# A selective-scan and token kernel on eight cores: the order of the work beside the scan steps, the constants' loading, and the first units of softplus

## The chip, the cores and the metric

The kernel runs on the 8 cores of one Trainium2 chip, two cores to an image. The time is that of the slowest core, in device microseconds, as a median of executions.

## The reference, cut to what matters

Four images of 96 channels and 64x64 pixels go through four layers. Layer 0 is the one at issue. Its core, for windows of 8x8 pixels (L = 64 positions) with 192 inner channels, 4 directions and 16 states:

```python
x_act = silu(gamma * x_norm + beta)              # x normalised over each image's channel
xz = ln(x_act) @ in_proj_w;  xc, z = split(xz)
xc = silu(conv3x3_depthwise(xc) + conv_b)
xs = stack([x0, x1, x0 reversed, x1 reversed])   # x1: the window transposed
dts, Bs, Cs = split(xs @ x_proj_w)
delta = softplus(dts @ dt_w + dt_b)
for each position:                               # the selective scan
    h = h * exp(delta * A) + (delta * u) * B;  y = (h * C).sum(states)
y = ln(sum of the 4 directions + D * xs) * silu(z)
x = x + alpha * (x_act + y @ out_proj_w)
```

Layer 1 is a sparse 25x25 depthwise convolution, layers 2 and 3 are linear attention and a quantised feed-forward block on tokens. The change touches none of them.

## The kernel before, in words

`space_block` is layer 0; `token_block` is the rest, behind it. A core works through its image in **8 chunks** of 8 windows (T = 512 positions, the free dimension of nearly every instruction), and each chunk through **32 steps**: 4 directions k times 8 pairs of states n. One step, `main(c, s)` on each engine:

- TensorE spreads the row of C over the partitions (`c_bank`, L393), folds the weighted states of step s - 3 into `y_a` (L424, and every second step `y_b` for two steps), then spreads the row of B for the step s + 1 (`b_bank`, L410). The source of a fold is read transposed for odd k. `c_bank` waits for ScalarE's copy of the one before (`c_copied`), `b_bank` for VectorE's `drive` of the step before (`driven`).
- ScalarE computes `decay` of step s + 1 (L576, exp of delta times A, three instructions), then copies `c_bank` (`c_all`, L583).
- VectorE multiplies `drive` = `dd` times `b_bank` (L741, two instructions) and runs the scan `hs` (L754, two instructions).
- GpSimd multiplies `hs` by `c_all` (L824).

**Beside the steps** stands the rest of the layer, cut into pieces. "prep" makes the input of the next chunk: MEAN and VAR (layer norm), CONV_A and CONV_B (nine taps for 128 and 64 channels, in four parts), GATE_A and GATE_B (silu of z), PROJ (the projection to B and C, split in three bf16 parts) and RANK (the projection to `dts`). "dt" makes six units of softplus and delta times u; a unit is a matmul on TensorE, six ACTIVATEs on ScalarE and four products and sums on GpSimd (parts 0 to 3, L869 to L877), and SP then copies it by four DMAs from `stage` to `dd`. "post" is the output norm, gate and projection of the chunk before (parts JOIN, 0, 1, 2). `STEPS_OF` says for each engine after which step each piece is issued; `run` issues them in that order behind `main(c, s)`. Every engine takes its instructions strictly in order, so a piece that waits holds the next step's `main` on that engine.

Nearly all these pieces share one PSUM bank, `work`. `take_bank` makes TensorE wait before a piece until the reader of the piece before it has read: for CONV_B that is VectorE's scaling in post 1 (`post_dve` at SCALED, L782), for RANK VectorE's `rest` in PROJ (L770). CONV waits further for `pad` (VAR, GpSimd, L833), PROJ for both `xs` products of CONV_B on GpSimd (L849, L856).

**Before the first step** the pieces of chunk 0 and part of chunk 1 run one behind the other in the order of `START`. SP first issues the loads: `norm_gb`, the image in four, then 17 constants on one semaphore, `const_in`. Among them is `taps`, the conv weights for each of 97 partitions, read from one row of the source by a broadcast. On all of `const_in` wait TensorE, ScalarE (ahead of `a_neg`, L548) and VectorE (ahead of `ln_lhs`, L717). From it comes the chain `ln_lhs` (VectorE), the product of norm and in-projection (TensorE, L379), `w_aug` (VectorE, L725), from which GpSimd makes `w_tap` (L810). ScalarE writes the activated image to `acted` (which lies in `hs`); SP copies chunk 0 of it to `hprep` and all of it to `act`. MEAN of chunk 0 waits for `w_aug` and for `hprep`, and VectorE centres (L759), ScalarE squares (L608).

Of the kernel before, what the change touches and what calls it, by code (L numbers as in the profile page):

```python
# [117 lines left out]
def space_block(nc, d, image, chunks):  # L118

    with ExitStack() as ctx:  # L120
# [158 lines left out]
        def _(sp):  # L279
# [4 lines left out]
            for dst, src in ((ident[:, :], d["ident"]), (fold[:, :], d["fold"]),  # L284
                             (sel_b[:, :, :], d["sel_b"]), (w_in, d["w_in"]), (gbl[:, :], d["gbl"]),
                             (taps, d["taps"].rearrange("(o t) n -> o t n", o=1).broadcast_to([C + 1, 9, DN])),
                             (w_proj_a[:, :, :, :], d["w_proj"][0:DA]), (w_proj_b[0:DB, :, :, :], d["w_proj"][DA:DN]),
                             (w_proj_b[DB:128, :, :, :], d["w_proj"][DA:DN]),
                             (w_dt[:, :, :], d["w_dt"]), (one_row[:, :], d["one_row"]),
                             (conv_row, d["conv_row"]), (a_neg[:, :, :, :], d["a_logs"]),  # L290
                             (d_all[:, :, :], d["d_all"]), (out_gb[:, :, :], d["out_gb"]), (w_out[:, :, :], d["w_out"]),
                             (alpha[:, :], d["alpha"].broadcast_to([C, 1]))):
# [1212 lines left out]
```

## Time and profile before

| | us |
|---|---|
| median of 3 runs | 1691.99 (1691.73 to 1713.97) |
| the profiled execution | 1693.6 |
| its span, core 2, the slowest | 1691.7 (others from 1683.9) |
| first to last `drive` of core 2 | 107.8 to 1492.8 |
| VectorE busy | 1410.0 (83%) |
| TensorE busy | 1291.2 (76%) |
| GpSimd busy | 1277.9 (76%) |
| ScalarE busy | 1006.4 (59%) |
| mean granted clock of TensorE, core 2 | 0.847 |

The span is from the first to the last instruction of a core. Busy shares are means over a start of some 108 us, a scan block of 1390 us and a token block of 195 us, with different limits; the views by stretch and in order of time separate them. In the trace PE is TensorE, DVE VectorE, ACT ScalarE, POOL GpSimd.

### The profile page before, as it was taken

What the parts mean: (1) busy time and instruction counts of PE and PEld (TensorE: products, weight loads), DVE (VectorE), ACT (ScalarE), POOL (GpSimd) and SP (SyncE); (2) the same over time, 40 slices, a digit from 0 to 9 for tenths busy, and PEclk for the clock granted to TensorE, in tenths of its full rate; (3) what the DMA queues carried; (4) which work ended last, traced back from release to release, by engine and by line L of the source; (5) the groups of instructions that cost most, each with busy time, mean ns of one, the idle gap of its engine ahead of it and who ended that gap; (6) DMA issues with size and microseconds to landing.
All of it is one profiled execution on the core that took longest, in us unless ns stands there. A gap on an engine that the chain in (4) does not pass through costs nothing. (4 is left out here: it accounts for less than half of the span.)

```text
span 1691.7 us, 12357 instructions; the slowest of 8 cores (1683.9 to 1691.7 us)
## 1 busy us (share of the span) xinstructions
PE 1291.2 (76%) x3330; PEld 312.3 (18%) x3330; DVE 1410.0 (83%) x1258; ACT 1006.4 (59%) x1703; POOL 1277.9 (76%) x581
## 2 busy tenths in 40 slices
PE   0757868787887889787978886878696877773986
PEld 0211111121121112111211121112111111110432
DVE  1049999979997999799979997999989999943374
ACT  2356665756675757575757665766666565421584
POOL 1359888969896998799879988898879898731352
PEclk9958979887888888898979797979797988775997
DMA  4022112211212121212121121121211221102000
GB/s 122 20 64 45 31 30 59 50 26 30 64 25 50 30 64 26 50 25 57 37 50 26 38 51 30 25 57 32 50 25 30 60 50 25 26 5 53 1 1 19
DMA packets 28639, 65.91 MB, mean 39 GB/s; under 512 B 7701, under 2 KB 12153, under 8 KB 28442
## 3 DMA queue, kind: packets, MB, share of 16 engines
q1 hardware_dynamic: 28570, 65.13, 16.7%
q8 instruction: 27, 0.44, 0.1%
q14 instruction: 42, 0.34, 0.1%
HBM read 8.81 MB, written 2.55 MB: 7 GB/s over the span
## 5 line engine op out<-in xcount | busy, mean ns | idle before, releaser
L824 POOL TENSOR_TENSOR hs<-hs,c_all 128x1536 f32<-128x1536 f32 x256 | 884.4, 3455 | 205.9 <-DVE hs L754 146.9
L754 DVE TENSOR_TENSOR_SCAN hs<-decay,drive 128x1024 f32<-128x1024 f32 (+1 forms) x512 | 867.4, 1734 | 0.0
L576 ACT ACTIVATE decay<-dd,a_neg 128x504 f32<-128x504 f32 x768 | 492.4, 704 | 362.7 <-DVE hs L754 291.0
L741 DVE TENSOR_TENSOR drive<-dd,b_bank 128x1024 f32<-128x1024 f32 (+1 forms) x512 | 461.2, 945 | 84.6 <-PE b_bank L410 72.7
L424 PE MATMUL y_a<-hs,fold 128*64 128x512 f32 x1024 | 429.1, 924 | 1.4 <-ACT y L662 0.8
L424 PE MATMUL y_b<-hs,fold 128*64 128x512 f32 x512 | 216.4, 932 | 0.0
L410 PE MATMUL b_bank<-rows,sel_b 96*128 96x512 bf16 x256 | 108.6, 424 | 122.4 <-DVE drive L741 121.0
L583 ACT ACTIVATE c_all<-c_bank 128x512 f32<-128x512 f32 x256 | 148.1, 579 | 87.1 <-PE c_bank L393 86.8
L465 PE MATMUL work<-pad,w_tap 97*128 97x512 f32 x270 | 143.1, 662 | 56.0 <-DVE y L782 51.9
L393 PE MATMUL c_bank<-rows,sel_b 96*128 96x512 bf16 x256 | 112.2, 438 | 82.5 <-ACT c_all L583 81.7
L410 PEld LDWEIGHTS b_bank<-rows,sel_b 96*128 96x128 bf16 x256 | 24.9, 97 | 478.1 <-DVE drive L741 308.6
L424 PEld LDWEIGHTS y_a<-hs,fold 128*64 128x64 f32 x1024 | 56.6, 151 | 126.8 <-issue 116.1
L465 PEld LDWEIGHTS work<-pad,w_tap 97*128 97x128 f32 x270 | 54.6, 209 | 111.0 <-DVE y L782 54.0
L495 PE MATMUL work<-dts,w_dt 32*128 32x512 f32 (+1 forms) x96 | 63.7, 747 | 12.7 <-ACT sig L597 10.6
L424 PEld LDWEIGHTS y_b<-hs,fold 128*64 128x64 f32 x512 | 45.7, 172 | 148.2 <-issue 147.9
L869 POOL TENSOR_TENSOR low<-low,ex 128x512 f32<-128x512 f32 x48 | 61.0, 1271 | 6.1 <-ACT low L653 6.1
L393 PEld LDWEIGHTS c_bank<-rows,sel_b 96*128 96x128 bf16 x256 | 25.5, 100 | 212.9 <-ACT c_all L583 117.0
L877 POOL TENSOR_TENSOR stage<-stage,xs 128x512 f32<-128x512 f32 x48 | 61.3, 1277 | 0.2
L874 POOL TENSOR_TENSOR stage<-stage,low 128x512 f32<-128x512 f32 x48 | 61.3, 1277 | 0.2
L871 POOL TENSOR_TENSOR stage<-lg,stage 128x512 f32<-128x512 f32 x48 | 61.1, 1273 | 0.0
L1340 POOL TENSOR_TENSOR xa<-xa,tok_rs 96x512 f32<-96x512 f32 x16 | 20.8, 1298 | 44.7 <-ACT tok_rs L1269 44.7
L1336 POOL TENSOR_TENSOR x<-xf,tok_rs 96x512 fp8e5<-96x512 f32 x12 | 15.8, 1313 | 49.2 <-ACT tok_rs L1269 49.2
(177 smaller groups left out, 1130.6 us busy)
## 6 DMA issues: line engine op xcount, KB each, us to landing
dd<-stage SPq DMA_DIRECT2D x192, 256.0 KB, 4.4
rows<-parts SPq DMA_DIRECT2D x96, 32.0 KB, 1.9
image<-in_x SPq DMA_DIRECT2D x4, 384.0 KB, 6.4
act_scratch<-hs SPq DMA_DIRECT2D x1, 1536.0 KB, 8.9
hact<-act_scratch SPq DMA_DIRECT2D x8, 192.0 KB, 2.5
hprep<-act_scratch SPq DMA_DIRECT2D x7, 192.0 KB, 2.4
strips<-field_scratch SPq DMA_DIRECT2D x4, 286.0 KB, 4.9
tokens_out<-tok_out SPq DMA_DIRECT2D x4, 192.0 KB, 2.1
```

Source lines behind the costliest of these rows:

```text
L393: pe.matmul(c_bank[:, :], sel_b[:, NPAIRS + n, :], rows[:, k, :], start=True, stop=True).then_inc(c_ready, 1)
L410: pe.matmul(b_bank[:, :], sel_b[:, n, :], rows[:, k, :], start=True, stop=True).then_inc(b_ready, 1)
L424: return pe.matmul(dst, fold[:, :], src, start=s < 1 + (t == TILES - 1), stop=t < TILES - 1 and s == NS - 1, skip_group_check=True)
L465: i = pe.matmul(bank[:, :], w_tap[:, t, m, :], pad[:, :, m // 3:m // 3 + PS, m % 3:m % 3 + PS], start=m == 0, stop=m == 8)
L495: pe.matmul(work[:, :], w_dt[ranks, v, :], dts[ranks, :], start=True, stop=True).then_inc(dt_full, 1)
L576: i = act.activation(dst[:, :, lo:hi], src[:, :, lo:hi], ACT.Exp, scale=a_neg[:, k, t, n:n + 1])
L583: act.activation(c_all[:, at(c, NS, s) % CRING, :], c_bank[:, :], ACT.Copy).then_inc(c_copied, 1)
L741: dve.tensor_tensor(drive[:, tiles, :], dd[:, place_no(c, k) % PLACES, tiles, 1, :], b_bank[:, :].rearrange("p (o t) -> p o t", o=1).broad ...
L754: dve.tensor_tensor_scan(dst, dec, drv, 0.0, ALU.mult, ALU.add).then_inc(scan_done, 1)
L824: pool.tensor_tensor(r, r, c_all[:, at(c, NS, s) % CRING, :].rearrange("p (o t) -> p o t", o=1).broadcast_to([128, TILES, T]), ALU.mult).t ...
L874: pool.tensor_tensor(tile[:, 0, :], tile[:, 0, :], low[:, n % 2, :], ALU.add).then_inc(dt_pool, 1)
L877: pool.tensor_tensor(tile[:, 1, :], tile[:, 0, :], xs[:, c % 2, 2 if kind else k % 2, :], ALU.mult).then_inc(dt_pool, 1)
```

## The change

It does four things, all in `space_block` and in the host's layout of the inputs.

- **Order.** The numbers of the pieces and most of their places in `STEPS_OF` change (below). GATE_A and GATE_B go behind RANK and the first two units, on every engine; CONV_B, MEAN and VAR go one step later, PROJ, RANK and the units 0 and 1 one step earlier (on TensorE, ScalarE and, for the units, GpSimd); post 1 goes one step earlier on ScalarE, VectorE and GpSimd. In step 3 TensorE takes the taps ahead of JOIN. `START` is reordered likewise.
- **Constants.** Two groups, two semaphores: `const_first` (gbl, ident, w_in, taps, conv_row, issued first) and `const_in` (the other 12). `taps` and `alpha` come ready copied for every partition from the host, with no broadcast read. The sums of the skip weights move behind MEAN.
- **Activations.** MEAN of chunk 0 and its centring read `acted`; the copy to `hprep` goes.
- **First units.** The four operations of the units 0 and 1 of chunk 0 run on VectorE.

```diff
-MEAN, VAR, CONV_A, CONV_B, GATE_A, GATE_B, PROJ, RANK = range(8)
+MEAN, VAR, CONV_A, CONV_B, PROJ, RANK, GATE_A, GATE_B = range(8)
...
     "tensor": {
-        ("dt", 2): (0,), ("post", JOIN): (3,), ("prep", CONV_A): (1, 2, 3, 4), ("dt", 3): (5,), ("post", 0): (6,),
-        ("dt", 4): (8,), ("post", 1): (10,), ("prep", CONV_B): (11, 12, 13, 14), ("dt", 5): (15,),
-        ("prep", GATE_A): (16,), ("prep", GATE_B): (17,), ("prep", PROJ): (19,), ("prep", RANK): (21,), ("dt", 0): (22,),
-        ("dt", 1): (24,), ("prep", MEAN): (26,), ("prep", VAR): (28,), ("post", 2): (30,),
+        ("dt", 2): (0,), ("prep", CONV_A): (1, 2, 3, 4), ("post", JOIN): (3,), ("dt", 3): (5,), ("post", 0): (6,),
+        ("dt", 4): (8,), ("post", 1): (10,), ("prep", CONV_B): (12, 13, 14, 15), ("dt", 5): (16,),
+        ("prep", PROJ): (18,), ("prep", RANK): (20,), ("dt", 0): (21,), ("dt", 1): (23,),
+        ("prep", GATE_A): (25,), ("prep", GATE_B): (26,), ("prep", MEAN): (27,), ("prep", VAR): (29,), ("post", 2): (30,),
     },
     "scalar": {
         ("dt", 2): (1,), ("post", JOIN): (2, 3), ("prep", CONV_A): (5,), ("dt", 3): (6,), ("post", 0): (8,),
-        ("dt", 4): (9,), ("post", 1): (11, 13), ("prep", CONV_B): (15,), ("dt", 5): (16,),
-        ("prep", GATE_A): (17,), ("prep", GATE_B): (18,), ("prep", PROJ): (20, 21), ("prep", RANK): (22,), ("dt", 0): (23,),
-        ("dt", 1): (25,), ("prep", MEAN): (28,), ("prep", VAR): (29,),
+        ("dt", 4): (9,), ("post", 1): (10, 12), ("prep", CONV_B): (16,), ("dt", 5): (17,),
+        ("prep", PROJ): (19, 20), ("prep", RANK): (21,), ("dt", 0): (22,), ("dt", 1): (24,),
+        ("prep", GATE_A): (26,), ("prep", GATE_B): (27,), ("prep", MEAN): (29,), ("prep", VAR): (30,),
     },
     "vector": {
-        ("post", 0): (7,), ("post", 1): (12,), ("prep", PROJ): (20,), ("prep", MEAN): (27,), ("post", 2): (31,),
+        ("dt", 0): (None,), ("dt", 1): (None,), ("post", 0): (7,), ("post", 1): (11,), ("prep", PROJ): (20,),
+        ("prep", MEAN): (28,), ("post", 2): (31,),
     },
     "gpsimd": {
         ("dt", 2): (2, 2, 3, 4), ("prep", CONV_A): (6, 6), ("dt", 3): (7, 7, 8, 9), ("dt", 4): (10, 10, 11, 12),
-        ("post", 1): (14, 15), ("prep", CONV_B): (16, 16), ("dt", 5): (17, 17, 18, 19), ("prep", GATE_A): (18,),
-        ("prep", GATE_B): (20,), ("prep", PROJ): (22,), ("dt", 0): (24, 24, 25, 26), ("dt", 1): (26, 26, 27, 28),
-        ("prep", VAR): (30,),
+        ("post", 1): (13, 14), ("prep", CONV_B): (17, 17), ("dt", 5): (18, 18, 19, 20),
+        ("prep", PROJ): (22,), ("dt", 0): (23, 23, 24, 25), ("dt", 1): (25, 25, 26, 27), ("prep", GATE_A): (28,),
+        ("prep", GATE_B): (29,), ("prep", VAR): (31,),
     },
...
-START = [("prep", 0, n) for n in range(USES)] + [("dt", 0, 0), ("dt", 0, 1), ("prep", 1, MEAN), ("prep", 1, VAR)]
+START = [("prep", 0, n) for n in (MEAN, VAR, CONV_A, CONV_B, PROJ, RANK)] + [("dt", 0, 0), ("dt", 0, 1)] + [
+    ("prep", 0, GATE_A), ("prep", 0, GATE_B), ("prep", 1, MEAN), ("prep", 1, VAR)]
...
+            for dst, src in ((gbl[:, :], d["gbl"]), (ident[:, :], d["ident"]), (w_in, d["w_in"]), (taps, d["taps"]),
+                             (conv_row, d["conv_row"])):
+                sp.dma_start(dst, src).then_inc(const_first, 16)
...
-            sp.wait_ge(acted_done, 1)
-            load_prep(0)
...
-            pe.wait_ge(const_in, 16 * NCONST)
+            pe.wait_ge(const_first, 16 * NFIRST)
             pe.wait_ge(setup_dve, 5)
-            pe.matmul(work[0:C + 1, 0:2 * DN], ln_lhs, w_in, start=True, stop=True).then_inc(setup_pe, 1)
-            pe.wait_ge(setup_dve, 9)
+            pe.matmul(y_a[0:C + 1, 0:2 * DN], ln_lhs, w_in, start=True, stop=True).then_inc(setup_pe, 1)
...
-                    pe.wait_ge(prep_loaded, 16 * (c + 1))
-                    i = pe.matmul(work[0:C, :], mean_c[:, :], hprep[:, :], start=True, stop=True)
+                    pe.wait_ge(*((prep_loaded, 16 * c) if c else (acted_done, 1)))
+                    i = pe.matmul(work[0:C, :], mean_c[:, :], hprep[:, :] if c else acted[:, 0, :], start=True, stop=True)
...
+                    if not (c or which):
+                        pe.wait_ge(const_in, 16 * NCONST)
...
-            dve.wait_ge(const_in, 16 * NCONST)
+            dve.wait_ge(const_first, 16 * NFIRST)
...
+            def first_units(n):
+
+                k, kind = DELTAS[n]
+                tile = stage[:, n % STAGES, :, :]
+                done = lambda i: dve.wait_ge(dt_pool, at(0, NV * DT_POOL, DT_POOL * n + i))
+                dve.wait_ge(prep_pool, POOL_LOW)
+                dve.wait_ge(dt_act, DT_ACT * (n + 1))
+                if n:
+                    done(0)
+                dve.tensor_tensor(low[:, n % 2, :], low[:, n % 2, :], ex[:, :], ALU.add).then_inc(dt_pool, 1)
+                dve.tensor_tensor(tile[:, 0, :], lg[:, :], tile[:, 0, :], ALU.add).then_inc(dt_pool, 1)
+                done(DT_SUM)
+                dve.tensor_tensor(tile[:, 0, :], tile[:, 0, :], low[:, n % 2, :], ALU.add).then_inc(dt_pool, 1)
+                done(DT_DELTA)
+                dve.tensor_tensor(tile[:, 1, :], tile[:, 0, :], xs[:, 0, 2 if kind else k % 2, :], ALU.mult).then_inc(dt_pool, 1)
...
-        "taps": f(f(L0_conv_conv_w).reshape(DN, 9).T),
+        "taps": f(np.repeat(f(L0_conv_conv_w).reshape(DN, 9).T[None], C + 1, 0)),
```

ScalarE's wait for `const_in` ahead of `a_neg` stays where it was.

## Rows read from the trace of the kernel before

Rows in order of time begin with the start in us and the duration in us of what stands in the row; the brackets at the end hold the engine's idle time in front of it and its releaser. Rows by stretch give, after the length, the busy time and count of PE, PEld, DVE, ACT and POOL, the granted clock, the share of the 16 DMA engines and GB/s.

**Rows 1.** Busy times by stretch: chunks 0 and 3, core 2.

```profile
107.78:274.30 166.52, 126.18 (x327) 28.73 (x327) 162.09 (x131) 109.29 (x188) 145.59 (x63) 0.86 0.18 40
...
626.88:803.50 176.62, 142.71 (x364) 31.80 (x364) 165.26 (x136) 114.44 (x197) 151.72 (x66) 0.87 0.18 41
```

**Rows 2.** VectorE in order of time, step 12 of chunk 3.

```profile
688.93 1.79 DVE L741 TENSOR_TENSOR drive<-dd,b_bank 128x1024 f32<-128x1024 f32 x2
...
693.95 1.37 DVE L782 SCALAR_TENSOR_TENSOR y<-y,out_gb,work 128x512 f32<-128x512 f32 x2
703.79 1.83 DVE L741 TENSOR_TENSOR drive<-dd,b_bank 128x1024 f32<-128x1024 f32 x2 [8.47 <-PE b_bank L410]
```

**Rows 3.** The page's costliest groups: VectorE's drive.

```profile
L741 DVE TENSOR_TENSOR drive<-dd,b_bank 128x1024 f32<-128x1024 f32 (+1 forms) x512 | 461.2, 945 | 84.6 <-PE b_bank L410 72.7
```

**Rows 4.** TensorE in order of time, steps 12 to 14 of chunk 3.

```profile
695.38 3.78 PE L465 MATMUL work<-pad,w_tap 97*128 97x512 f32 x4 [9.22 <-DVE y L782]
...
703.59 1.88 PE L465 MATMUL work<-pad,w_tap 97*128 97x512 f32 x4
...
710.43 0.38 PE L393 MATMUL c_bank<-rows,sel_b 96*128 96x512 bf16 x1
...
714.54 0.39 PE L410 MATMUL b_bank<-rows,sel_b 96*128 96x512 bf16 x1
```

**Rows 5.** TensorE, step 10 of chunk 3: second matmuls of post 1.

```profile
681.93 1.12 PE L512 MATMUL work<-pre,mean_d 64*128 64x512 f32 x2
```

**Rows 6.** GpSimd in order of time, step 17 of chunk 3.

```profile
729.96 1.30 POOL L856 TENSOR_TENSOR xs<-pre,sig 64x512 f32<-64x512 f32 x1
```

**Rows 7.** TensorE, steps 19 to 21 of chunk 3: PROJ and RANK.

```profile
737.24 1.06 PE L482 MATMUL work<-xs,w_proj_a 128*32 128x512 f32 x8
...
742.98 1.08 PE L424 MATMUL y_a<-hs,fold 128*64 128x512 f32 x4
...
748.09 1.94 PE L482 MATMUL work<-xs,w_proj_a 128*32 128x512 f32 x8
```

**Rows 8.** Busy times by stretch, while RANK runs.

```profile
748.00:751.80 3.80, 3.80 (x17) 0.40 (x16) 3.80 (x3) 1.11 (x3) 3.80 (x2) 0.50 0.74 147
```

**Rows 9.** TensorE in order of time, step 27 of chunk 3.

```profile
777.71 0.61 PE L393 MATMUL c_bank<-rows,sel_b 96*128 96x512 bf16 x1 [3.56 <-ACT c_all L583]
...
782.15 0.61 PE L410 MATMUL b_bank<-rows,sel_b 96*128 96x512 bf16 x1
```

**Rows 10.** ScalarE in order of time, step 31 of chunk 3.

```profile
801.24 1.93 ACT L576 ACTIVATE decay<-dd,a_neg 128x504 f32<-128x504 f32 x3 [5.85 <-DMA dd<-stage]
```

**Rows 11.** All engines in order of time, after the constants' landing.

```profile
42.00 0.28 ACT L548 ACTIVATE a_neg<-a_neg 128x96 f32<-128x96 f32 x1 [19.36 <-DMA alpha<-in_alpha]
...
44.78 5.32 POOL L810 TENSOR_TENSOR w_tap<-w_aug,dd 97x1152 f32<-97x1152 f32 x3 [37.27 <-DVE w_aug L725]
...
47.53 0.63 ACT L608 ACTIVATE lg<-hprep 96x512 f32<-96x512 f32 x1 [4.93 <-DVE hprep L759]
```

**Rows 12.** Busy times by stretch: image, constants, the token block's constants.

```profile
5.00:9.00 4.00, 0.00 (x0) 0.00 (x0) 2.56 (x4) 0.00 (x0) 2.45 (x2) 1.00 0.96 246
13.00:17.00 4.00, 0.00 (x0) 0.00 (x0) 0.63 (x4) 3.96 (x5) 0.00 (x0) 1.00 0.06 26
1541.00:1543.00 2.00, 0.00 (x0) 0.00 (x0) 1.80 (x7) 0.00 (x0) 0.00 (x0) 0.50 0.07 22
```

**Rows 13.** DMA issues: the tap table and w_v.

```profile
dd<-in_taps SPq DMA_DIRECT2D x1, 654.8 KB
...
w_v<-in_w_v SPq DMA_DIRECT2D x1, 72.8 KB
```

**Rows 14.** All engines in order of time, before the first step.

```profile
95.18 0.68 DVE L759 TENSOR_TENSOR hprep<-hprep,work 96x512 f32<-96x512 f32 x1 [12.82 <-PE work L452]
...
99.41 1.26 POOL L877 TENSOR_TENSOR stage<-stage,xs 128x512 f32<-128x512 f32 x1
...
107.67 3.74 ACT L576 ACTIVATE decay<-dd,a_neg 128x504 f32<-128x504 f32 x6 [5.44 <-DMA dd<-stage]
```

More of the change, by code:

```diff
@@ L250, in bank_of @@
         def bank_of(c, n):
-            return c_bank if c == 0 and n in (CONV_B, GATE_B, RANK) else work
+            return c_bank if c == 0 and n in (CONV_B, RANK) else work
         def unit_ready(e, c, k):
@@ L283, in _ @@
                              d["x"][c:c + LOAD].rearrange("n c t -> c n t")).then_inc(image_in[c // LOAD], 16)
[L284 to L292, printed above, removed]
+            for dst, src in ((gbl[:, :], d["gbl"]), (ident[:, :], d["ident"]), (w_in, d["w_in"]), (taps, d["taps"]),
+                             (conv_row, d["conv_row"])):
+                sp.dma_start(dst, src).then_inc(const_first, 16)
+            for dst, src in ((w_proj_a[:, :, :, :], d["w_proj"][0:DA]), (w_proj_b[0:DB, :, :, :], d["w_proj"][DA:DN]),
+                             (w_proj_b[DB:128, :, :, :], d["w_proj"][DA:DN]), (one_row[:, :], d["one_row"]),
+                             (w_dt[:, :, :], d["w_dt"]), (a_neg[:, :, :, :], d["a_logs"]), (sel_b[:, :, :], d["sel_b"]),
+                             (fold[:, :], d["fold"]), (d_all[:, :, :], d["d_all"]), (out_gb[:, :, :], d["out_gb"]),
+                             (w_out[:, :, :], d["w_out"]), (alpha[:, :], d["alpha"])):
                 sp.dma_start(dst, src).then_inc(const_in, 16)
@@ L389, in main @@
                 if not (c or s):
+                    pe.wait_ge(setup_dve, 9)
                     choose_b(0, 0)
@@ L587, in silu @@
                 t, m = i % 2, DB if i == 3 else DA
-                bank = bank_of(c, CONV_A + i)
-                act.wait_ge(prep_full, at(c, USES, CONV_A + i + 1))
+                n = (CONV_A, CONV_B, GATE_A, GATE_B)[i]
+                bank = bank_of(c, n)
+                act.wait_ge(prep_full, at(c, USES, n + 1))
                 if i >= 2:
@@ L614, in prep @@
                 elif n in (CONV_A, CONV_B, GATE_A, GATE_B):
-                    silu(c, n - CONV_A)
+                    silu(c, n - CONV_A if n <= CONV_B else 2 + n - GATE_A)
                 elif n == PROJ and part == 0:
@@ L758, in prep @@
                     dve.wait_ge(prep_full, at(c, USES, MEAN + 1))
-                    dve.tensor_tensor(cent[:, :], hprep[:, :], work[0:C, :], ALU.subtract).then_inc(prep_dve, 1)
+                    dve.tensor_tensor(cent[:, :], hprep[:, :] if c else acted[:, 0, :], work[0:C, :],
+                                      ALU.subtract).then_inc(prep_dve, 1)
+                    if c == 0:
+                        sum_skips()
                 else:
@@ L791, in work_part @@
                     prep(c, n)
+                elif what == "dt":
+                    first_units(n)
                 else:
@@ L862, in work_part @@
                     pool.tensor_tensor(parts[:, 2, :], rest[:, :], parts[:, 1, :], ALU.subtract).then_inc(prep_pool, 1)
-                elif what == "dt":
+                elif what == "dt" and (c or n >= 2):
                     done = lambda i: pool.wait_ge(dt_pool, at(c, NV * DT_POOL, DT_POOL * n + i))
@@ L874, in work_part @@
                         pool.tensor_tensor(tile[:, 0, :], tile[:, 0, :], low[:, n % 2, :], ALU.add).then_inc(dt_pool, 1)
-                    else:
+                    elif part == 3:
                         done(DT_DELTA)
@@ L878, in work_part @@
                                            ALU.mult).then_inc(dt_pool, 1)
-                else:
+                elif what == "post":
                     j, m = part, (DA, DB)[part]
```

39 lines of the change are left out of this document (21 added, 18 removed).

## The prediction

> **What bounds the kernel now.** The spans of the eight cores lie between 1683.9 and 1691.7 us; the slowest, core 2, is read. Three views in this order: the stretches, chunk by chunk; the groups with the releaser of their idle time; the instructions of VectorE and TensorE around the longest wait.
>
> The scan block is 8 chunks of 32 steps, from 107.8 to about 1496.7 us. In a middle chunk (chunk 3) VectorE is busy for 165.3 us of 176.6. Chunk 0, with no post work beside it, idles 4.4 us [rows 1]. VectorE is the bound, with 11 us of stall in each of chunks 1 to 6. The six together last from 274.3 to 1332.8 us: 176.4 each. An undisturbed step is 5.02 us, from 688.93 to the 693.95 at which VectorE turns to the work beside it [rows 2]. The group of `drive` names who causes the stall: 72.7 us of its idle time, 24 waits, ended by TensorE's `b_bank`, the longest 8.47 us in chunk 3 [rows 2, 3].
>
> That one repeats in six chunks, at step 12. After step 11 TensorE comes to the first taps of CONV_B, which reuse `work` and wait for VectorE's scaling of post 1 (L782), and that stands behind step 12. So TensorE idles 9.22 us, takes the taps at half clock (3.78 us for four; 1.88 once warm), then c_bank, the folds of step 9 and only then the `b_bank` of step 13 [rows 4]. Half clock is here a granted clock near 0.5, 1.2 GHz in place of 2.4. VectorE idles 8.47 us [rows 2].
>
> **Part 1: the order beside the steps.** VectorE's post 1 goes from step 12 to 11, ScalarE's root in front of it from 11 to 10, CONV_B on TensorE from 11-14 to 12-15. Now VectorE's scaling is done when step 12 begins, and TensorE asks for it only after issuing `b_bank` of step 13. The root must be there 5.02 us into step 11: post 1's matmuls in step 10 (from 678.90) end 4.15 us into it [rows 5], two ACTIVATEs of about 0.65 us follow, 5.5 in all, that is 0.5 us into step 11. Gain 8.47 us a chunk. The 1.37 us of scaling stay.
>
> Do the taps now push a `b_bank` over the edge? Warm, two taps take 1.88 us, so three 2.8; from c_bank to `b_bank` with the folds of k=1 between are 4.1 us where a step folds y_b too (every second one) [rows 4], and 2.03 less where it doesn't. From 1.85 us into step 13 (`drive` done): 0.2 + 1.75 + 4.1 puts `b_bank` of 15 at 2.9 into step 14; 0.2 + 2.6 + 2.3 gives 3.0 into 15; 0.2 + 1.75 + 4.1 gives 4.0 into 16, done 4.4, before 5.02. Nothing; if a TensorE term is 10% short, up to 1.3.
>
> What is late next is PROJ, moved from 19 to 18 while GpSimd's two products `xs` go from 16 to 17. GpSimd ended them 1.2 us into step 18 (which began at 730.05; 729.96 + 1.30); now 1.2 us into 19 [rows 6]. TensorE reaches PROJ about 2 us into 18, waits 4 us, and after such a gap runs it at 1.2 GHz, not 2.4: 3.7 us as at 748.09, where the granted clock is 0.50 after 3.50 us of idling, not the 2.0 of 737.24, where it is 1.00 (two groups of matmuls, one is shown) [rows 7, 8]. 1.25 + 3.7 + 0.35 (c_bank) + 1.0 (fold) + 0.4 (b_bank) = 6.7 into step 19: **1.7 us** stall, between 0 (warm) and 3.9 (GpSimd 2 us behind). Behind PROJ are queued c_bank of 19, hence ScalarE's copy and GpSimd's product of 19.
>
> RANK, from 21 to 20, waits for VectorE's `rest` after step 20: done 5.68 into a step of 5.60, plus 3.7 at half clock, 1.8 for c_bank, fold and b_bank: 5.6 into step 21, **0.6 us** (0 to 1.7).
>
> Step 27 has a stall now: ScalarE waits for GpSimd's sum before the second unit of `dt`, TensorE idles 3.56 us for the copy of c_bank, restarts at half clock, and `b_bank` comes 6.35 us into the step (from 775.80) [rows 9]. All of this moves one step ahead; in place of the skip product and the k=3 folds come those of k=2, 1.08 warm [rows 7], twice that at half clock: after 1.9, c_bank 0.5, y_a 1.9, y_b 1.4 (the clock returning), b_bank 0.4, 6.1: stall **1.1 us** (1 to 2). The gates in 25 and 26 fill time in which TensorE waited; ScalarE takes their 2.4 us each after the copies, and `b_bank` of 28 lands 4.1 us into 27 (bound 0.9). The second unit of `dt` is ready a step earlier, so the 5.85 us for which ScalarE waits for its landing in step 31 [rows 10] go, with the 0.5 us they cost VectorE in the next step 0. JOIN behind three taps is 2.6 us later; ScalarE then restarts 2.3 us into step 4, `decay` is due at 1.8 into 5: nothing.
>
> Sum: 165.2 busy + 1.7 + 0.6 + 1.1 = **168.6** for 176.4: six times 7.8 = 46.8. Chunk 0: 162.1 + 3.4 = 165.5 for 166.5, 1.0. Chunk 7 and the token block, 200 us, do not change.
>
> **Part 2: constants in two groups, ready-made copies.** All constants are in at 42.00, and nothing starts earlier [rows 11]. From 13 us to the landing the queues trickle: 26 GB/s at a DMA share of 0.06, one engine of 16, where the image before ran at 246 [rows 12]. 655 KB [rows 13] of taps at 26 GB/s is 26 us: it is the tap table, and the later transfers each leave their last share behind it. The table is now 97 real rows in place of 97 readings of one. That does not spread it: `w_v`, 97 rows too, without any repetition in its source [rows 13], went at 22 GB/s and a share of 0.07 [rows 12]. So the first group (table and conv_row behind it) lands 1.7 us earlier than the table did (fold and sel_b, 416 KB, no longer in front; 416/246), near 38 us, and the whole set again at 42.
>
> By the Trainium skill (DMA: Bandwidth & Descriptors, "Why a DMA increments its semaphore by 16 and not by 1") the engines of a copy are the largest number up to 16 that divides the slowest dimension on both sides; 97 gives one engine with either source. The share of 0.06 and that of `w_v` agree.
>
> What is gained is the order behind it. Before: ln_lhs, product, w_aug, mean, centring, square: 42.00 to 47.53 [rows 11]. Now mean waits for neither w_aug nor the copy to `hprep`: 38 + 4.9 = 42.9. But ScalarE still sits at the wait for the whole set ahead of `a_neg` (two of 0.28): 42.65. The later, 42.8, counts: **4.7 us** (3 to 5.5). GpSimd's w_tap (5.32 + 0.72), from 40.7, ends at 46.8, `pad` is due at 47.0: hidden by 0.2 us.
>
> **Part 3: the first units on VectorE.** Four operations of GpSimd, 89.41 to 94.58, become four of VectorE; it shows none with both inputs in SBUF of this shape, the nearest is its subtraction at 0.68: 2.8 with gaps. The second unit's ScalarE part begins 1.1 us earlier and the unit is ready 3.5 us earlier (100.67 to 97.2) [rows 14]. But the gates now stand behind the units, ahead of the mean of chunk 1, on one bank: 94.3 (end of unit 2 on ScalarE), gate A to 96.7, gate B's product after A's second reading 95.4 to 97.5, its reading to 98.6, mean, centring, square to 102.1, variance to 104.1, two ACTIVATEs to 105.5, and then the first `decay`, which was at 107.67 [rows 14] (matmuls of 2.02 us as at the mean of chunk 0, activations of 0.63). **2.2 us** (0 to 3.5, where the landing would bind).
>
> **Sum:** 46.8 + 1.0 + 4.7 + 2.2 = 54.7; span 1691.7 - 54.7 = 1637.0. The profiled execution took 1693.6, 1.9 beside its span, and the median of the runs is 1692.0; so 1637.3, rounded **1637**.
>
> **Rivals.** (A) The ready-made table spreads over 16 engines. For it: every table of 96 or 128 rows does. Against: `w_v`. Then 2.07 MB at 246 GB/s are in by 20 us, ScalarE's activations and table load set the end (22.6), the square is at 23.4: 19.4 us more, **1618**. (B) The stall turns into others: GpSimd has lost the pause in step 12 in which it caught up (151.7 busy of 176.6 us [rows 1], now of 169) and is 2 us behind; PROJ costs 3.9, RANK 1.7, taps 1.3, steps 26 and 27 1.9: 8.8, a chunk of 174.0, chunk 0 4.4 longer: 14.4 - 4.4 + 6.9 gained, **1675**. The 2% is lost from 6.4 us of new stall a chunk. (C) Slower: PROJ at 18 and RANK at 20 are each the pattern of CONV_B at 11, TensorE asking for a buffer whose reader is late, with c_bank and b_bank queued behind. At that row's price, 8.47 each, a chunk is 165.2 + 16.9 + 1.1 = 183.2, six are 40.8 longer, chunk 0 13.6; less 6.9: **1739**. The change stops paying at 5.1 us each and is slower by 2% from 7.5. Against: the folds there are of k=2, 1.08 us in place of 2.03 [rows 7], and the awaited work ends before or at the step's edge. (D) The change does not do what it says: ScalarE's wait for the root runs past 5 us into step 11 and the stall only moves; 4.5 us of margin speak against it, it is within (B).
>
> **Chances.** Forecast 0.70, A 0.08, B 0.17 with D, C 0.05. The forecast's own spread is 1620 to 1660: lower ends of the unknown stalls 1.1 a chunk (six times 2.3 less), upper 6.5. Range 1612 to 1664, which takes in A and leaves most of B and all of C out. A measurement here tells 2%, that is 1658: faster 0.82, same 0.13, slower 0.05.
>
> **What would show it.** Right: step 12 of 5.0 us and step 11 of 6.3; `drive`'s idle time for `b_bank` down from 72.7 us to about 25, in steps 19, 21 and 26; one DMA engine busy until 37 us, `a_neg` at 42; the first square near 42.8; the first `drive` near 100. Wrong: idle time of more than 4 us before `b_bank` in any step, `decay` waiting for `dd` landings at step 23, or `a_neg` near 23 us.

## Result and the profile after

The changed kernel takes 1651.2 us (median; 1649.5 to 1662.8), the kernel before 1700.2 in the same comparison. The ratio, 0.975 with a 95% interval of 0.970 to 0.980, leaves disturbed executions out; that is why it is nearer to one than the quotient of the medians. The profiled execution took 1652.7 us, its slowest core, core 5, 1650.9.

The means over the eight cores, from the start of each step's first `drive`:

| | before | after | forecast |
|---|---|---|---|
| first square (ScalarE) | 47.7 | 42.7 | 42.8 |
| first `drive` | 106.9 | 99.5 | near 100 |
| chunk 0 | 166.3 | 167.7 | 165.5 |
| chunks 1 to 6, each | 176.2 | 170.4 | 168.6 |
| chunk 7 | 158.5 | 158.0 | unchanged |
| last `drive` to the end | 198.1 | 197.0 | unchanged |

The difference: 7.4 in the start, -1.4 in chunk 0, six times 5.8 and 1.6 at the end, 42.5 us; forecast were 54.7. Chunks 1 to 6 by step: how far the mean of a step is over 5.02 us (the steps left out are at 5.02 or 5.04; step 31 with post 2 is 0.64 over in both):

| step | before | after | what it is |
|---|---|---|---|
| 0 | 0.30 | 0 | `b_bank` late behind ScalarE's wait for `dd` [rows 10], mostly in chunks 1 and 3 |
| 2 | 0 | 1.07 | new |
| 7 | 1.17 | 1.17 | VectorE's own work, post 0 |
| 11, 12 | 0 and 9.82 | 1.29 and 0 | post 1's scaling; before also the stall |
| 14 | 1.11 | 0 | |
| 19 | 0 | 2.14 | new, PROJ |
| 20 | 0.58 | 0.61 | own work, `rest` |
| 21 | 0 | 0.91 | new, RANK |
| 26, 27 | 0 and 1.88 | 1.42 and 0 | the stall ahead of the gates; before with the mean in it |
| 28 | 0 | 0.48 | own work, mean |

Busy times of core 5 by stretch, chunks 0 and 3; the columns are those of [rows 1]:

```profile
101.24:269.36 168.12, 135.38 (x335) 30.12 (x336) 162.30 (x130) 111.06 (x191) 145.65 (x63) 0.81 0.18 41
612.02:782.02 170.00, 143.17 (x366) 30.81 (x364) 165.22 (x137) 113.59 (x196) 151.72 (x67) 0.89 0.19 42
```

In chunk 3 VectorE is as busy as in [rows 1], 165.2 us, in a chunk that is 6.6 us shorter. The page's group of `drive` answers to [rows 3]: 84.6 us of idle time, 72.7 of them for `b_bank`, have become 41.9, all for `b_bank`.

```profile
L746 DVE TENSOR_TENSOR drive<-dd,b_bank 128x1024 f32<-128x1024 f32 (+1 forms) x512 | 461.6, 946 | 41.9 <-PE b_bank L409 41.9
```

VectorE in order of time, core 5: steps 11 and 12 of chunk 3, then the `drive` that begins steps 20, 22 and 27 of chunk 3 and step 3 of chunk 4. The bracket is idle time, so what the step before lost:

```profile
673.43 1.37 DVE L790 SCALAR_TENSOR_TENSOR y<-y,out_gb,work 128x512 f32<-128x512 f32 x2
674.72 1.82 DVE L746 TENSOR_TENSOR drive<-dd,b_bank 128x1024 f32<-128x1024 f32 x2
676.45 3.38 DVE L759 TENSOR_TENSOR_SCAN hs<-decay,drive 128x1024 f32<-128x1024 f32 x2
679.76 1.20 DVE L746 TENSOR_TENSOR drive<-dd,b_bank 128x1024 f32<-128x1024 f32 x1
...
716.57 1.83 DVE L746 TENSOR_TENSOR drive<-dd,b_bank 128x1024 f32<-128x1024 f32 x2 [1.62 <-PE b_bank L409]
...
728.86 1.23 DVE L746 TENSOR_TENSOR drive<-dd,b_bank 128x1024 f32<-128x1024 f32 x1 [1.55 <-PE b_bank L409]
...
755.67 1.83 DVE L746 TENSOR_TENSOR drive<-dd,b_bank 128x1024 f32<-128x1024 f32 x2 [1.61 <-PE b_bank L409]
...
799.02 1.23 DVE L746 TENSOR_TENSOR drive<-dd,b_bank 128x1024 f32<-128x1024 f32 x1 [1.86 <-PE b_bank L409]
```

Behind the scaling there is no pause where [rows 2] have 8.47 us. Of the four new ones the first three were forecast, the last was not. TensorE in order of time, the same core: the taps of CONV_B in steps 12 and 14, PROJ, RANK, the copy's wait in step 26, and CONV_A's taps in step 1 of chunk 3 and of chunk 4:

```profile
620.60 1.99 PE L464 MATMUL work<-pad,w_tap 97*128 97x512 f32 x4 [1.30 <-ACT stage L648]
...
676.82 1.88 PE L464 MATMUL work<-pad,w_tap 97*128 97x512 f32 x4
...
687.90 2.78 PE L464 MATMUL work<-pad,w_tap 97*128 97x512 f32 x6
...
711.19 1.94 PE L483 MATMUL work<-xs,w_proj_a 128*32 128x512 f32 x8 [3.96 <-POOL xs L882]
713.06 1.83 PE L487 MATMUL work<-xs,w_proj_b 64*32 64x512 f32 x8
714.81 0.39 PE L392 MATMUL c_bank<-rows,sel_b 96*128 96x512 bf16 x1
715.13 1.08 PE L423 MATMUL y_a<-hs,fold 128*64 128x512 f32 x4
...
722.34 1.94 PE L483 MATMUL work<-xs,w_proj_a 128*32 128x512 f32 x8 [3.40 <-DVE yln L778]
...
750.87 0.61 PE L392 MATMUL c_bank<-rows,sel_b 96*128 96x512 bf16 x1 [2.59 <-ACT c_all L584]
...
790.60 3.78 PE L464 MATMUL work<-pad,w_tap 97*128 97x512 f32 x4 [1.31 <-ACT stage L648]
...
886.87 0.61 PE L392 MATMUL c_bank<-rows,sel_b 96*128 96x512 bf16 x1
887.41 1.71 PE L423 MATMUL y_a<-hs,fold 128*64 128x512 f32 x4
```

The taps of CONV_B run at once and warm, 1.88 us for four, where [rows 4] have 9.22 us of waiting and 3.78. PROJ waits 3.96 us for GpSimd's `xs` and RANK 3.40 us for VectorE's `rest`, each then slow as in [rows 7]. The last two rows are behind the PROJ of chunk 4: there `c_bank` and the fold are slow too (0.61 and 1.71 for 0.39 and 1.08), and the stall is 2.6 us, not 1.6. In step 1 the same pause of 1.3 us stands ahead of the same four taps, and they take 1.99 us in chunk 3 and 3.78 in chunk 4. The granted clock, third column from the end, is the difference (stretches of core 5: taps of step 1 in chunks 3 and 4, then PROJ):

```profile
620.60:622.50 1.90, 1.90 (x5) 0.77 (x5) 1.90 (x3) 1.84 (x4) 0.32 (x2) 1.00 0.45 132
790.60:794.20 3.60, 3.60 (x5) 1.33 (x5) 3.60 (x5) 3.54 (x7) 2.04 (x2) 0.50 0.26 79
711.20:714.80 3.60, 3.60 (x16) 0.39 (x16) 3.60 (x3) 0.71 (x2) 3.60 (x2) 0.53 0.00 0
```

In the kernel before, core 2, the same taps came without a pause, 3.54 us into step 1 of chunk 4 (which began at 808.58):

```profile
812.12 1.98 PE L465 MATMUL work<-pad,w_tap 97*128 97x512 f32 x4
```

The start, all engines in order of time, answers to [rows 11]: first group 39.04 (38.1 in the mean of the cores), `a_neg` 42.64 (the wait for the whole set), square 43.60, 0.36 us behind the second `a_neg` and held by VectorE's centring, `pad` right behind GpSimd's addition for `w_tap`.

```profile
39.04 0.27 DVE L719 TENSOR_SCALAR stage<-ident,gbl 96x96 f32<-96x96 f32 x1 [22.98 <-DMA stage<-in_conv_row]
...
42.64 0.28 ACT L549 ACTIVATE a_neg<-a_neg 128x96 f32<-128x96 f32 x1 [19.03 <-DMA alpha<-in_alpha]
...
43.60 0.63 ACT L610 ACTIVATE lg<-hprep 96x512 f32<-96x512 f32 x1 [0.36 <-DVE hprep L764]
...
47.24 0.72 POOL L841 TENSOR_TENSOR w_tap<-w_tap,stage 1x256 f32<-1x256 f32 x1
48.04 1.26 POOL L859 TENSOR_TENSOR pad<-hprep,lg 96x512 f32<-96x512 f32 x1
```

The first step, VectorE in order of time, where [rows 14] have the end of the start before:

```profile
101.24 1.83 DVE L746 TENSOR_TENSOR drive<-dd,b_bank 128x1024 f32<-128x1024 f32 x2 [3.36 <-PE b_bank L409]
103.91 3.40 DVE L759 TENSOR_TENSOR_SCAN hs<-decay,drive 128x1024 f32<-128x1024 f32 x2 [0.85 <-ACT decay L577]
```

### The profile page after: what moved, and what is told of

Read it like the earlier page. It is cut to its first block and busy times, and to the rows that moved or that the text cites. A ratio compares the mean times of both kernels' runs of the same rounds, so it can differ in the third digit from the quotient of the medians.

```text
span 1650.9 us, 12404 instructions; the slowest of 8 cores (1636.7 to 1650.9 us)
## 1 busy us (share of the span) xinstructions
PE 1298.6 (79%) x3330; PEld 308.8 (19%) x3330; DVE 1417.0 (86%) x1266; ACT 1005.2 (61%) x1703; POOL 1268.7 (77%) x573
## 5 line engine op out<-in xcount | busy, mean ns | idle before, releaser
L746 DVE TENSOR_TENSOR drive<-dd,b_bank 128x1024 f32<-128x1024 f32 (+1 forms) x512 | 461.6, 946 | 41.9 <-PE b_bank L409 41.9
L584 ACT ACTIVATE c_all<-c_bank 128x512 f32<-128x512 f32 x256 | 147.6, 577 | 43.0 <-PE c_bank L392 42.9
L483 PE MATMUL work<-xs,w_proj_a 128*32 128x512 f32 x120 | 28.3, 1032 | 56.4 <-POOL xs L882 32.6
L496 PE MATMUL work<-dts,w_dt 32*128 32x512 f32 (+1 forms) x96 | 58.5, 691 | 9.8 <-ACT sig L599 7.4
```

What stands on the lines that cost most here:

```text
L496: pe.matmul(work[:, :], w_dt[ranks, v, :], dts[ranks, :], start=True, stop=True).then_inc(dt_full, 1)
L584: act.activation(c_all[:, at(c, NS, s) % CRING, :], c_bank[:, :], ACT.Copy).then_inc(c_copied, 1)
L746: dve.tensor_tensor(drive[:, tiles, :], dd[:, place_no(c, k) % PLACES, tiles, 1, :], b_bank[:, :].rearrange("p (o t) -> p o t", o=1).broad ...
```

## Experiments

Times "first drive", "chunk" (mean of 1 to 6) and excess of a step are means over the eight cores of the profiled execution, as in the tables above. "Step 26" is its excess over 5.02 us.

### The order alone, and the start alone

The first kernel is the one before with the new order of the pieces, the second the one before with the two groups of constants, the ready-made copies, the mean of chunk 0 from `acted` and the first units on VectorE.

```diff
# order alone: from the kernel before
-    ("prep", CONV_B): (11, 12, 13, 14) ... ("prep", PROJ): (19,), ("prep", RANK): (21,)
+    ("prep", CONV_B): (12, 13, 14, 15) ... ("prep", PROJ): (18,), ("prep", RANK): (20,)
# start alone: from the kernel before
-    17 constants on const_in, taps and alpha by broadcast
+    5 on const_first, 12 on const_in, taps and alpha in full
+    vector: ("dt", 0): (None,), ("dt", 1): (None,)
```

> The kernel before with the new order of the pieces (STEPS_OF, START) alone; constants, activations and first units as before. Theory (the order removes the stall at CONV_B and costs new ones at PROJ, RANK and the second unit of dt): the last drive minus the first falls by as much as in the changed kernel, by some 33 to 40 us on each core, the first drive stays within 2 us of the 106 to 108 us of before; in all 0.977 to 0.981 of the kernel before, some 1658 us. Rival (the gain comes in good part from the start): 0.99 or more.

> The changed kernel with the order of the kernel before: constants in two groups, mean from the activations, first units on VectorE. Theory: the start is shorter by what the setup chain gives, 4 to 5 us, and by the units' 3.5 us, which here count fully, because the gates are ahead of the units again: 7 to 9 us, 0.995; step 12 is again 14.9 us long. Rival (the replicated table or the shorter start matter more): 0.990 or less.

Order alone: 1655.3 us, ratio 0.980 (0.976 to 0.984); first drive 107.5, chunk 170.3, and the steps of the changed kernel: 0.80 at 2, 2.08 at 19, 1.04 at 21, 1.46 at 26. Start alone: 1685.0 us, ratio 0.997 (0.995 to 0.999); first drive 99.3, chunk 176.3 with the 9.82 at step 12. The two ratios multiply to 0.977, the changed kernel has 0.975. In the mean span of the cores the order alone gives 37.8 us and the start alone 6.9, the changed kernel 42.5. So most of the gain is the order's, and the parts touch in one place: chunk 0 takes 165.5 us with the order alone, 166.2 with the start alone and 167.7 with both. The last experiment looks at that.

### PROJ, RANK and two units back to their old steps

```diff
-    tensor: PROJ (18,), RANK (20,), dt 0 (21,), dt 1 (23,);  scalar: (19, 20), (21,), (22,), (24,)
+    tensor: PROJ (19,), RANK (21,), dt 0 (22,), dt 1 (24,);  scalar: (20, 21), (22,), (23,), (25,)
-    gpsimd: dt 0 (23, 23, 24, 25), dt 1 (25, 25, 26, 27)
+    gpsimd: dt 0 (24, 24, 25, 26), dt 1 (26, 26, 27, 28)
```

> The changed kernel with PROJ, RANK and the units 0 and 1 at their steps of before (19, 21, 22, 24 on TensorE); CONV_B, post 1, gates, MEAN and VAR stay at the new steps. Theory (PROJ at 18 waits for GpSimd's products, RANK at 20 for VectorE's remainder): the stalls of steps 19 and 21, together 3.4 us a chunk, go, and a chunk takes 167 to 168 us; in seven chunks 18 to 24 us, some 1630 us, 0.963 of before. Against it stands that the second unit lands a step later, which cost 0.5 us. Rival (the stalls only move, as the bank chain is one step shorter to the gates at 25): a chunk of 170 to 172, 0.975 as the changed kernel.

1640.7 us, ratio 0.970 (0.968 to 0.971); chunk 169.0. The excess at 19 and 21 is gone: the moves of PROJ and RANK cost the 3.05 us of the two steps. But step 26 rose from 1.42 to 3.87, so of these moves only 0.6 us a chunk came back. The chunk is 1.4 us shorter because step 2 fell as well, from 1.07 to 0.29: its pause of 1.3 us is still there in most chunks, but half clock follows it less often, and no run shows why. Where that comes from shows in three views of core 4, chunk 3 (step 26 begins at 738.00): GpSimd's second sum of unit 0, ScalarE's first reading of unit 1, gate A on TensorE.

```profile
738.47 1.26 POOL L898 TENSOR_TENSOR stage<-lg,stage 128x512 f32<-128x512 f32 x1
```
```profile
739.81 0.60 ACT L647 ACTIVATE ex<-work 128x512 f32<-128x512 f32 x1 [3.81 <-issue]
```
```profile
740.95 2.07 PE L472 MATMUL work<-pad,w_aug 97*128 97x512 f32 x2 [5.48 <-ACT stage L648]
```

In the code ScalarE's unit 1 waits for this sum (`dt_pool` at DT_SUM). It ends at 739.73, ScalarE starts at 739.81 after 3.81 us of idling, and TensorE waits 5.48 us for ScalarE to have read the bank, with c_bank, the folds and `b_bank` behind it. The profile names no releaser for ScalarE's wait; the next experiments tell it.

### The gates a step later

```diff
-    tensor: GATE_A (25,), GATE_B (26,), MEAN (27,);  scalar: GATE_A (26,), GATE_B (27,)
+    tensor: GATE_A (26,), GATE_B (27,), MEAN (28,);  scalar: GATE_A (27,), GATE_B (28,)
```

Made on the variant before this one; and once more with the split tap table below.

> The variant with PROJ, RANK and the two dt units at the steps of the kernel before (measured: chunks of 169.0 us, one stall left, 3.87 us at step 26, 1640.7 us), and now the gates and the mean also one step later, as before: GATE_A 26, GATE_B 27, MEAN 28 on TensorE, GATE_A 27 and GATE_B 28 on ScalarE. VAR stays. Theory (that stall is TensorE standing at GATE_A in step 25 until ScalarE has read the bank, which waits for GpSimd's sum; a step later the bank is free in time): the 3.87 us fall to between 1 and 2, at step 27 where the kernel before has 1.9, chunks of 166.3 to 167.3, 1624 to 1630 us, ratio 0.960 to 0.963. Rival (the chain gates, mean, variance is now too tight, as VAR stays at 29): a new stall of 2 to 4 us at steps 28 to 30, chunks of 169 or more, 1640.

> The previous variant (order of PROJ, RANK, units, gates and mean as in the kernel before, post 1, its root, the convolution's taps and xs as changed) with the tap table's transfer issued as 96 rows and 1 row. Theory (the start and the chunks are independent sums): the first drive at 80 as in the changed kernel with the split table, the chunks as in the previous run, 19 to 21 us less than that run, about 1605, ratio 0.949. Rival (the start brings the cores' transfers into one another or the order's slack is used up): less than 15 us of the 19.4 arrive.

1649.7 us, ratio 0.974 (0.971 to 0.977), chunk 170.0. The theory fell. Step 26 is at 5.02, but step 27 is 2.39 over and step 28 2.19, of which the mean's own work is about 0.5 (0.48 in the changed kernel). Step 27 has the old wait. TensorE, core 7, steps 27 and 28 of chunk 3 (748.78 and 756.44 in this profile):

```profile
751.35 0.61 PE L392 MATMUL c_bank<-rows,sel_b 96*128 96x512 bf16 x1 [2.89 <-ACT c_all L584]
751.88 1.97 PE L430 MATMUL y_b<-xs,skip_b 64*64 64x512 f32 x2
753.78 2.08 PE L423 MATMUL y_a<-hs,fold 128*64 128x512 f32 x4
755.79 0.61 PE L409 MATMUL b_bank<-rows,sel_b 96*128 96x512 bf16 x1
```

ScalarE is as late as before, and now TensorE stands at c_bank behind its copy; that costs 2.39 us in place of 3.87. Step 28 is the rival's tight chain of gates and mean: TensorE now takes the mean in step 28, behind gate B, and VectorE's centring, which stayed at step 28, waits for it:

```profile
763.21 0.68 DVE L764 TENSOR_TENSOR hprep<-hprep,work 96x512 f32<-96x512 f32 x1 [1.65 <-PE work L451]
```

So moving TensorE's pieces moved the wait by a step and added a second one of 1.7 us; step 2 rose from 0.29 to 1.05 as well. The cause was left where it was.

With the split table: 1636.2 us, ratio 0.966 (0.961 to 0.971), chunk 169.8, first drive 80.5, which is 19.0 earlier. By the medians that is 13.5 us less, by the mean span of the profiled executions 22.0. Its four executions lie between 1626.7 and 1644.4, so this run doesn't decide between the expected 19 to 21 and the rival's less than 15.

### GpSimd's parts of these units a step earlier

On the variant with PROJ and RANK at their old steps; the second kernel has the split table too.

```diff
-    gpsimd: dt 0 (24, 24, 25, 26), dt 1 (26, 26, 27, 28)
+    gpsimd: dt 0 (23, 23, 24, 25), dt 1 (25, 25, 26, 27)
```

> The variant with PROJ, RANK and the first two dt units at the steps of the kernel before on TensorE and ScalarE (measured: chunks of 169.0 us, one large stall, 3.87 us at step 26), with one more edit: GpSimd's parts of these two units one step earlier, dt 0 at (23, 23, 24, 25) and dt 1 at (25, 25, 26, 27), where the changed kernel has them. Theory (the stall at step 26 starts with GpSimd: its product of unit 0 ends 1.7 us into step 26, ScalarE waits for it from 3.0 us into step 25 with the first reading of unit 1, and TensorE stands at gate A behind that reading; in the slot before, the product ends near 1.2 us into step 25): the stall at 26 falls to between 0 and 1 us, chunks of 165.2 to 166.3 us, 1613 to 1622 us, ratio 0.953 to 0.959. Rival (ScalarE's reading is bound by something else, its own decay activations): step 26 keeps more than 2 us of its stall, 1630 or more. Second rival (GpSimd then waits for ScalarE's logarithm and its products for the folds come late): drive waits grow at steps 24 and 25.

> The previous variant with the tap table's transfer issued as 96 rows and 1 row. Theory: start and chunks add, 19.5 us less than the previous run, 1594 to 1603 us, ratio 0.942 to 0.948. Rival (a part of the start's gain is given back later): less than 15 us.

1622.9 us, ratio 0.960 (0.958 to 0.961); chunk 166.15; step 26 0.09, step 27 0.28. ScalarE and then TensorE of core 0, the same place as above (step 25 begins at 726.72):

```profile
729.60 0.58 ACT L647 ACTIVATE ex<-work 128x512 f32<-128x512 f32 x1
```
```profile
730.72 1.16 PE L472 MATMUL work<-pad,w_aug 97*128 97x512 f32 x2 [1.54 <-ACT stage L648]
```

ScalarE no longer waits, gate A waits 1.54 us in place of 5.48 and runs near full clock. That shows the cause of the stall at 26: one slot on GpSimd. With the split table 1605.1 us, ratio 0.949 (0.947 to 0.951), first drive 79.6, chunk 166.2: 17.8 us less in the medians, 19.3 at the first drive and 19.4 in the mean span of the profiled executions. Start and chunks add, as expected, though the medians show 1.7 us less than 19.5; the rival's "less than 15" is out.

### The third unit on ScalarE a step earlier

First on the changed kernel, then on the fastest variant.

```diff
-    scalar: ("dt", 2): (1,)
+    scalar: ("dt", 2): (0,)
```

> The changed kernel with ScalarE's part of the third dt unit in step 0 instead of step 1, one number of the table. Theory (the stall at step 2, 1.9 us in about every second chunk, begins in step 1: TensorE has caught up, comes to the first taps of CONV_A 2.24 us into the step and waits until 3.5 for ScalarE to have read the bank; the pause is followed in some chunks by the half clock, and b_bank of step 2 comes late): with the reading in step 0 TensorE doesn't wait, step 2 is 5.02 us in all chunks, chunks shorter by 1.07 us, about 1644 to 1647 us, ratio 0.971 to 0.974. Rival (the pause is only a sign and the clock falls for the two matmuls of 97 rows anyway): step 2 stays at 6.95 in every second chunk. Second rival (the unit's activations now stand ahead of the decay of step 1): VectorE waits for decay at steps 1 and 2.

> The same edit on the fastest variant so far (1605.1 us: PROJ, RANK and the first units as in the kernel before, GpSimd's parts one step earlier, tap table in two copies), whose step 2 is 0.85 us over 5.02 in the mean. Theory: step 2 at 5.02, chunks of 165.3 us for 166.2, 1600 us, ratio 0.945 to 0.947. Rivals as in the run on the changed kernel: no difference, or new waits for decay at steps 1 and 2, 1605 to 1610.

On the changed kernel 1639.8 us, ratio 0.968 (0.965 to 0.972): step 2 is at 5.02 in every chunk but chunk 1 (5.24 to 5.42), the chunk 169.0. Step 19 also fell, from 2.14 to 1.70, so the gain is 1.46 us a chunk, more than the 1.07 expected. TensorE, core 5, step 1 of chunk 3, has no pause and the warm 1.88 us:

```profile
612.87 1.88 PE L464 MATMUL work<-pad,w_tap 97*128 97x512 f32 x4
```

On the fastest variant 1597.9 us, ratio 0.944 (0.939 to 0.949), chunk 165.4, which is nearly VectorE's busy time. `drive` waits for `b_bank` 9.9 us in that whole execution. Of all the versions run this is the best.

### The tap table as 96 rows and 1 row

In the changed kernel, then in the kernel before, where the source stays one row that is read again for each partition.

```diff
-    (taps, d["taps"])
+    (taps[0:C], d["taps"][0:C]), (taps[C:C + 1], d["taps"][C:C + 1])
# kernel before: both parts still broadcast reads of one row, [C, 9, DN] and [1, 9, DN]
```

> The changed kernel with the load of the tap table in two DMAs, of 96 rows and of 1 row. Theory (a table of 97 rows goes through one DMA engine for 26 us, one of 96 rows through sixteen): all constants are in near 20 us, ScalarE's activations and its table load (to 23 us) set the end, the first square is near 24 us in place of 43.6, and the kernel gains 18 to 20 us more: 1631 us, 0.964 of before. Rival (it is the number of bytes or the small rows of the later constants that take the time): less than 3 us more.

> The kernel before, where the tap table is read by all 97 rows from one copy of it in memory, with that one copy into SBUF issued as two: 96 rows and 1 row, both still reading the single copy. Theory (the row count of 97 puts the whole transfer on one DMA engine, whether or not its source is repeated): the constants are in 18 to 20 us earlier, first square near 28 us instead of 47.7, first drive near 88, ratio 0.988 to 0.990, chunks unchanged at 176.2. Rival (the repeated read of one source is what holds it on one engine, and the ready-made table helped by being real rows): DMA share stays at 0.06 until 42 us, square at 47.7, 1692, ratio 1.00.

Changed kernel: 1630.7 us, ratio 0.964 (0.962 to 0.965), first drive 80.1 for 99.5, chunks alike (170.5). Kernel before: 1673.6 us, ratio 0.990 (0.985 to 0.995), first drive 86.0 for 106.9, first square 25.9 for 47.7. Stretches in the order of [rows 12], changed kernel with the split on core 5, then the kernel before with it on core 1:

```profile
13.00:17.00 4.00, 1.33 (x2) 0.64 (x3) 0.87 (x6) 3.96 (x5) 0.00 (x0) 1.00 1.06 254
```
```profile
13.00:17.00 4.00, 0.00 (x0) 0.00 (x0) 1.51 (x6) 2.96 (x4) 0.00 (x0) 1.00 1.02 212
```

254 and 212 GB/s at a share of 1, where [rows 12] have 26 at 0.06. Other transfers run beside the table; its own 97 packets of 6912 bytes can be told apart in the traces of the slowest cores. They run one behind the other from 11.5 to 38.5 us in the kernel before and from 11.5 to 38.4 in the changed one, about 0.28 us each; with the split they run from 9.8 to 14.2 in the changed kernel and from 12.0 to 17.2 in the one before. Since the repeated read of a single row spread as well once it was 96 rows, the row count decides, not the repetition. The `a_neg` and the square of the changed kernel with it are where rival (A) put them, 22.6 and 23.4:

```profile
22.82 0.28 ACT L550 ACTIVATE a_neg<-a_neg 128x96 f32<-128x96 f32 x1
...
23.44 0.63 ACT L611 ACTIVATE lg<-hprep 96x512 f32<-96x512 f32 x1
```

By the Trainium skill (DMA: Bandwidth & Descriptors, "Why a DMA increments its semaphore by 16 and not by 1") a copy uses the largest number of engines up to 16 that divides the slowest dimension on both sides, which for 97 rows is one and for 96 sixteen. Both runs agree with it: 27 us for the table in one piece, 4.4 and 5.2 us in two.

### The first units back on GpSimd

```diff
-    vector: ("dt", 0): (None,), ("dt", 1): (None,)     # ahead of the first step, chunk 0
+    gpsimd: the four parts of both units, as in all other chunks
```

> The changed kernel with the softplus parts of the first two units of chunk 0 back on GpSimd (four operations), all else as changed. Theory (the units are ready earlier on VectorE, but the gates and the second chunk's mean chain behind them on ScalarE bind the first step, so the move gives 2.2 of its 3.5 us): the first drive starts 2 to 3 us later than in the changed kernel (mean over the cores 99.5, so 101.5 to 102.5), square to first drive 58.5 to 59.5 us instead of 56.8, chunks of 170.4 as before, 1653.5 us, a ratio to the kernel before of 0.977. Rival (the landing of the unit binds, nothing behind it): 3.5 us or more, first drive at 103 or later, 1655. Second rival (the units were covered anyway): no change, first drive 99.5, 1651.

1650.5 us, ratio 0.977 (0.972 to 0.981): by the medians no difference from the changed kernel. In the profile the first drive is at 102.6 for 99.5, 3.1 later, but step 0 is 5.17 for 5.98 and chunk 0 165.4 for 167.7. VectorE of core 4 there:

```profile
103.93 1.83 DVE L746 TENSOR_TENSOR drive<-dd,b_bank 128x1024 f32<-128x1024 f32 x2 [6.63 <-DMA dd<-stage]
```

With the units on GpSimd the landing of `dd` ends the start. With them on VectorE `b_bank` behind the gates, the mean and the variance does, and `decay` comes 0.85 us after that. The 2.3 us that remain at the second step were the forecast. 1.5 of them go in chunk 0's steps 6, 19, 21 and 26, which are longer in the changed kernel by 0.18, 0.09, 0.89 and 0.42. Steps 21 and 26 of chunk 0 are also long with the split table (1.16 and 1.54 over, first drive at 80.1) and short with the order alone (0.55 and 1.19), so this goes with the units on VectorE, whenever the first step begins. In the long ones TensorE is at half clock behind RANK (`c_bank` 0.61 us for 0.39); why it is so there more often was not found.

## Why the prediction came out as it did

The sign and the size class were right; 1651 lies inside the range, 14 us above the 1637. Most of the miss is one term, the new stalls in a chunk, and one of these stalls the prediction put at nothing. Point by point:

- **The stall at step 12.** Right in cause, place and size: step 12 at 5.0, step 11 at 6.3, taps warm in 12 to 15. The order alone gives most of the gain. The sum also takes away the 1.11 us that step 14 had over, without naming it; it went. JOIN behind the taps cost nothing, steps 3 to 5 are at 5.02.
- **PROJ at 19, RANK at 21, gates at 26.** Right in place and mechanism, too small in size: 1.7, 0.6 and 1.1 were forecast, 2.14, 0.91 and 1.42 measured. The working let the clock come back behind the delayed piece, 6.7 us for step 19. That is what chunk 3 shows (6.71), but in half of the chunks c_bank and the fold stay at 1.2 GHz too and the step takes 7.6 to 7.9. The clock after a pause had two outcomes, and the sum took the cheaper one.
- **Step 2, the term that was missing.** The prediction followed JOIN behind CONV_A's taps, but not the taps themselves. Before, TensorE came to them at 3.54 us into step 1, because the wait for `dd` in step 31 had made it late, and the bank had just been read. The prediction booked the end of that wait as a gain of 0.5 us in step 0; it was 0.30. TensorE without the delay comes at 2.24, waits 1.3 us, and 1.9 us are lost in about every second chunk, 1.07 in the mean. One edit on ScalarE removed the pause and the stall, so this is shown.
- **The chunk's sum.** This is the step of the prediction that failed: "165.2 busy + 1.7 + 0.6 + 1.1 = 168.6". Stalls of 5.5 us in place of 3.4 make 170.4: step 2 has 1.07 us of the difference, the other three together 1.07. In the means over the cores a chunk gained 5.8 us where 7.8 were forecast, over six chunks 11.9 us less, and chunk 0 lost 2.4 against its forecast; the start gave 0.5 and the end 1.6 more than forecast, which leaves the 12.2 by which 42.5 falls short of 54.7. The other 1.7 of the 14 us are the slowest core, which fell by 40.8 us and not by the mean's 42.5. Of the 1.6 at the end, 0.4 are step 0 of chunk 7; the rest has no cause shown, and it made the miss smaller.
- **`drive`'s idle time.** Forecast about 25 us, measured 41.9, for the same reason.
- **Chunk 0.** Forecast 1.0 shorter, measured 1.4 longer: 0.8 is `decay`, which the prediction had as the end of the start and which the first `drive` no longer waits for; the rest are the same stalls at their longer form.
- **Constants.** Right that the table stays at one engine's rate to the end, and right in size, 5.0 us gained for the 4.7 forecast. Of the two chains the mean's is the later on every core, not `a_neg`: ScalarE idles 0.29 to 0.79 us between `a_neg` and the square. The prediction has 42.9 for the one and 42.65 for the other and goes on with 42.8. Its 1.7 us for `fold` and `sel_b` out of the way do not show: on the two cores whose packets are recorded the table begins at 11.5 and ends at 38.5 and 38.4. Nor do the queues trickle without a break; from 17 to 36 us the kernel before moves 65 GB/s in the mean, as the other constants pass beside the table. `pad`, forecast as hidden by 0.2 us, was not hidden: ScalarE's root ended at 47.75, GpSimd's addition at 47.96, and `pad` began at 48.04.
- **First units.** The mechanism, gates on the path, and the size, 2.2 for 2.3 to the second step, were right. The estimate of 0.68 for a VectorE operation came out at 0.69. By the Trainium skill (VectorE: DVE Perf Modes, the section on the TRN2 errata) a float32 addition of 512 elements takes 691 ns; the trace agrees. That the gain doesn't reach the end of the kernel (0.7 us in the mean span) was not foreseen.

Of the rivals, (A) did not happen by itself and was right about what it would give: 19.4 us at the first drive. (B), stalls turning into others, is where the kernel went by two fifths of the way: new stalls of 5.5 us, between the forecast's 3.4 and the 8.8 there. (C) lacked its price: the two waits cost 2.1 and 0.9, not 8.47 each. What was queued behind them was the same as behind CONV_B, but the awaited work was due shortly behind a step's edge, not behind a whole step.

## What to carry to other kernels

When a wait goes away, an engine arrives earlier at everything behind it: go through its next waits for one whole period, also those that were met only just in time. If a piece waits, ask which engine holds the result that ends the wait, and move that one; moving the waiting pieces moved the stall by a step and brought a second one, moving GpSimd's part by one slot took 2.9 us a chunk away. Look at the share of DMA engines in the start: here one transfer of 97 rows cost 19 us.

## What the runs showed of the hardware

- The same instruction stream behind the same pause of 1.3 us ran at a granted clock of 1.00 in one chunk and 0.50 in the next (four taps 1.99 and 3.78 us). The step behind took 5.02 or 6.95 us, on two cores now and then 5.4, so a sum needs more than one size.
- The instruction stream on VectorE repeats to 0.02 us: undisturbed steps took 5.02 us, few of them up to 5.04, on all eight cores and in all kernels, which is what makes an excess of 0.3 us in one step readable.
- 96 of 97 rows in one transfer and the last in another moved the constants at 254 GB/s in place of 26, and from a repeated source row at 212.
